# Starting the second mixer's steps one tile earlier beside a graph hop on Trainium2

### What does this kernel compute?

```python
def _gnn_layer(x, row, col, W, b, g, beta):
    neigh = x[col]
    agg = jax.ops.segment_sum(neigh, row, num_segments=n)
    ...
    h = (x + agg / deg) @ W.T + b
    ...                                  # layer norm hn
    return jax.nn.silu(hn)

# _L1_mix_ref
q = jax.nn.elu(q) + 1.0
k = jax.nn.elu(k) + 1.0
kv = jnp.einsum('nshd,nshm->nhmd', k, v)
ksum = jnp.sum(k, axis=1)
z = 1.0 / (jnp.einsum('nlhd,nhd->nlh', q, ksum) + EPS_ATTN)
t = jnp.einsum('nlhd,nhmd,nlh->nlhm', q, kv, z).reshape(n, f, c)
x1 = layer_norm(t + x, ln1_g, ln1_b)
h = jax.nn.gelu(jnp.einsum('nfc,oc->nfo', x1, W1) + b1, approximate=False)
y = jnp.einsum('nfc,oc->nfo', h, W2) + b2
return layer_norm(y + x1, ln2_g, ln2_b)

# reference
xn = _layernorm(x, axis=-1)
x = x + _L1_gnn_ref(xn, edge_index, ...) + _L1_mix_ref(xn[None], ...)[0]
x = x + _L1_ffn_ref(_layernorm(x, axis=-1)[None], ...)[0]
```

### What was edited?

ACT and DVE advance the mixer by two steps from tile 1 on, where it was tile 2. TensorE does steps 1 and 2 of the first batch directly behind chunk (0,2); what was step 1 behind (1,2) is now step 3 there, and every later step comes two places sooner than it did, at both of the places of each tile (behind the thirteenth matmul and at the end). The waits for the keys' sums and the weights move along with the first step. No work is added or taken away, and no other line differs.

```diff
         def mixer_steps(m):
 
-            return 0 if m < 2 else 2
+            return 0 if m < 1 else 2
...
                 if (m, half) == (1, 1):
                     gnn_lin(NB - 1)
-                if (m, half) == (1, 2):
+                if (m, half) == (0, 2):
                     pe.wait_ge(S("m2_kvbd"), 2)
                     pe.wait_ge(S("L1b_weights"), 32)
+                    advance(steps, 2)
                 if (m >= 2 and half != 1) or (m, half) == (1, 2):
                     advance(steps)
```

### Where does the old version spend its time?

How to read it: one execution, slowest core, us unless ns; L and a number is a source line. 1 busy time by engine, 2 the same in 40 slices (tenths; PEclk the granted TensorE clock), 3 DMA queues, 4 the chain that set the end, 5 groups by cost and what they waited for, 6 DMA issues and landing times.

```text
span 3032.9 us, 31894 instructions
## 1 busy us (share of the span) xinstructions
PE 2555.4 (84%) x12390; PEld 2166.3 (71%) x12390; DVE 1101.6 (36%) x2580; ACT 424.4 (14%) x752; POOL 1544.9 (51%) x1067
## 2 busy tenths in 40 slices
PE   0068876998987899999997699769999999898698
PEld 0057775777766688888886588758888887777476
DVE  4088875224224140000112311154443645555422
ACT  0001101111111100000000233310001321212222
POOL 2367767777777777677776777777300000000000
PEclk9996766999999999999998799979999999999799
DMA  9976664445443476667665453355534333232000
GB/s 360 349 231 175 184 202 82 73 56 90 68 73 43 60 202 149 149 149 158 148 152 107 119 161 122 111 102 115 115 106 119 111 107 105 85 106 64 32 18 26
DMA packets 238698, 377.67 MB, mean 125 GB/s; under 512 B 142657, under 2 KB 161994, under 8 KB 228426
## 3 DMA queue, kind: packets, MB, share of 16 engines
q1 hardware_dynamic: 99658, 297.06, 32.2%
q0 software_dynamic: 138912, 78.86, 17.4%
HBM read 366.03 MB, written 97.03 MB: 153 GB/s over the span
## 4 chain that ended last, share of the span: by engine, by line
PE 53%; POOL 20%; DVE 9%; issue 7%; DMA 5%; another core or an unknown queue 3%; ACT 2%; SPq 1%; POOLq 0%; DVEq 0%; ACTq 0%
PE PS L953 25%; POOL weight_cells L510 18%; PE PS L1046 7%; PE PS L772 4%; PE PS L760 4%; PE PS L1122 3%; DMA weight_cells<-wts,addr 3%; PE PS L1006 2%; PE PS L1014 2%; PE PS L922 2%; DMA big<-in_L_experts,weight_row 1%; PE PS L780 1%; PE PS L753 1%; POOL expert_results L551 1%
## 5 line engine op out<-in xcount | busy, mean ns | idle before, releaser
L953 PE MATMUL PS<-big,hid 125*125 125x256 f32 x3750 | 823.1, 380 | 0.5 <-ACT big L699 0.5
L510 POOL DMA_INDIRECT weight_cells<-wts,addr x416 | 667.9, 1606 | 304.7 <-issue 149.3
L953 PEld LDWEIGHTS PS<-big,hid 125*125 125x125 f32 x3750 | 703.0, 188 | 109.5 <-ACT big L699 1.3
L510 POOL DMA_INDIRECT count_cells<-cnt,addr x416 | 666.9, 1603 | 216.7 <-issue 139.5
L884 PE MATMUL PS<-hid,big 128*128 128x32 f32 x832 | 142.0, 342 | 188.1 <-DMA cols<-in_L_cols 102.9
L922 PE MATMUL PS<-big,hid 125*125 125x256 f32 x1250 | 284.2, 387 | 8.5 <-DMA hid<-weight_cells 8.2
L884 PEld LDWEIGHTS PS<-hid,big 128*128 128x128 f32 x832 | 142.0, 268 | 191.1 <-DMA cols<-in_L_cols 103.1
L922 PEld LDWEIGHTS PS<-big,hid 125*125 125x125 f32 x1250 | 239.5, 193 | 45.8 <-issue 8.3
L1046 PE MATMUL PS<-big,hid 125*125 125x257 f32 x630 | 144.9, 383 | 0.3 <-DVE big L1562 0.2
L1046 PE MATMUL PS<-big,pT 125*125 125x257 f32 x620 | 140.9, 380 | 0.3 <-DVE big L1565 0.3
L1006 PE MATMUL PS<-hid,big 128*128 128x128 f32 x1024 | 128.6, 280 | 9.2 <-DMA big<-in_L_experts,weight_row 9.2
(11 more groups left out here) (285 smaller groups left out, 3015.1 us busy)
## 6 DMA issues: line engine op xcount, KB each, us to landing
hid<-weight_cells SPq DMA_DIRECT2D x100, 500.0 KB, 3.6
weight_cells<-big POOLq DMA_DIRECT2D x25, 1562.5 KB, 38.5
count_cells<-zero_strip SPq DMA_DIRECT2D x25, 1562.5 KB
hid<-weight_cells SPq DMA_DIRECT2D x125, 312.5 KB, 2.9
hid<-weight_cells SPq DMA_DIRECT2D x50, 562.5 KB, 3.9
big<-keys SPq DMA_DIRECT2D x26, 1024.0 KB, 4.7
hid<-count_cells SPq DMA_DIRECT2D x50, 500.0 KB, 3.5
hid<-count_cells SPq DMA_DIRECT2D x63, 312.5 KB, 2.9
```

What stands on the lines that cost most here:

```text
L510: g.indirect_dma_start(to, bass.IndirectOffsetOnAxis(ap=addr[:, j:j + 1], axis=0), value[:, j:j + 1], None, compute_op=ALU.add).then_inc(S ...
L953: ins = T.matmul(bank(HB0 + q % HBN)[0:TP, 0:D], ring(k % RING, CHW)[0:TP, (d - lo) * TP:(d - lo + 1) * TP], HOP_IN[h][:, d, 0:D], start=( ...
```

### How fast was the old version?

| | |
|---|---|
| median of three runs | 3034.29 us (3033.76 to 3043.82) |
| profiled execution, its time and span | 3034.62 us, span 3032.9 us |
| PE busy | 2555.4 us (84%) |
| DVE busy | 1101.6 us (36%) |
| ACT busy | 424.4 us (14%) |
| hop 4's matmuls and what lies between them | about 2399 to 2808 us of the span |
| of it 2432 to 2530 us: PE busy, granted clock | 98.00 of 98.00 us, 1.00 |
| 2530 to 2630 us | 86.25 of 100.00 us, 0.91 |
| 2630 to 2730 us | 94.32 of 100.00 us, 0.98 |
| 2730 to 2782 us | 45.21 of 52.00 us, 0.90 |
| 2808 to 2839 us | 4.42 of 31.00 us, 0.55 |

### What was predicted before the run?

TensorE bounds hop 4's first half, then shares the bound with the in-order VectorE and ScalarE chain. Gains of 4.6 us at the end and 9.5 us from collisions sum to 14 us; a little taken off gives 3021 us, range 3012 to 3030.

### What happened to the run time?

The kernel now needs 0.56% less time.

The changed kernel takes 3021.82 us (median of six runs, 3014.53 to 3025.66), the kernel before 3037.28 us over its six runs. The ratio is 0.9944 (95% interval 0.9929 to 0.9959), so 0.56% faster, about 17 us (the two medians lie 15.5 us apart). The profiled execution was the fastest of the six (3014.53 us, span 3012.8 us, 20.1 us under the span before). Of these 20.1 us, 1.25 lie ahead of hop 4 and 0.92 behind it, where nothing was changed; 17.93 us lie between the hop's first matmul and the product that follows it (428.35 us before, 410.42 after).

What follows compares the result with a forecast made beforehand.

Steps and rivals of the forecast that it cites:

- the wait of 8.18 us: Hop 4, ahead of a query projection: put down to step 9 and the affine stage in one tile; becomes about 3.7 us.
- start: Start of the mixer in hop 4: a new wait of 1.3 us, where projection follows transposes at once.
- second batch's x1: Second batch in hop 4, ahead of its transposes of x1: a wait of 3.9 us after the change.
- third batch's projection: Third batch's query projection in hop 4: the wait of 8.18 us becomes about 3.7, as one with the stats stage shows.
- third batch's phi behind the affine stage: Third batch's attention products in hop 4: the 4.69 us wait moves here from the fifth batch.
- fourth batch's x1: Fourth batch in hop 4, ahead of its transposes of x1: the wait of 3.75 us falls to under 1.
- fifth batch's x1: Fifth batch in hop 4, ahead of its transposes of x1: a new wait of 1.9 us.
- the waits of 2.39 and 3.69: Hop 4, third batch's transposes of x1 and fifth batch's projection: both vanish, the 3.69 because it now meets the mean stage.
- phi behind the stats stage: Fifth batch's attention products in hop 4: about 2.8 us of wait is kept after the 4.69 moves to the third.
- the clock: Products behind waits in hop 4 run at a lower granted clock: about 13 us lost before; waits with clock losses 39, then 29.5.
- The tail: TensorE's wait for VectorE behind hop 4: shrinks from 20 us to about 17; with products now lying earlier, 4.6 us gained.
- The other side: Whole kernel: new collisions and the back-to-back start cost about as much as the old ones, 3036 us; slower by over 0.5%: 0.04.

### Why was the prediction right, and which terms were too small?

In the hop, TensorE does the matmuls of 25 tiles and between them the steps of the mixer's five batches: transposes, query projection, attention products, transposes of x1, hidden and second product. VectorE and ScalarE do their share of the same steps (among them ScalarE's copy of the transposes, VectorE's phi, which the attention products need, and step 9, the mixer's output norm), and in the same in-order streams the stages of the hop's own norm: stats, affine with ScalarE's silu, summed, last_norm and mean. The tail is TensorE's wait for VectorE behind the hop.

**The main cause.** The kernel became 0.56% faster (ratio 0.9944, 0.9929 to 0.9959) because the shift by one tile changed which stage of the hop's norm stands between two mixer steps in the in-order streams of VectorE and ScalarE. With the same instructions TensorE's waits inside the hop fell from 27.47 to 18.46 us, its work there ran at a higher granted clock (380.88 to 375.79 us), and the wait for VectorE behind the hop fell from 20.00 to 16.17 us. Together that is 17.93 us of the 20.1 us between the two profiled executions; the medians of six lie 15.5 us apart. With the early start kept, but the fifth batch and the end of the hop put back, the ratio to the kernel before was 0.9966 (0.9953 to 0.9978), and 11.6 of the 17.9 us stayed, 1.98 us of waits, 3.84 us of tail and half a microsecond of work short of the whole. So about two thirds come from the first four batches and the freed projection of the fifth, one third from the fifth batch's other steps and the end.

**The largest wait was one of order on ScalarE.** The prediction put the wait of 8.18 us down to step 9 and the affine stage falling into one tile. In the kernel before, ScalarE's copy of the next batch's transposes stood behind a silu that waited 10.71 us for VectorE. With this copy alone put ahead of the silu in the kernel before, that wait went to zero, no other wait grew, and the kernel was faster by 0.45% (ratio 0.9955, 0.9940 to 0.9970). This one moved instruction gives most of what the whole change gives (0.9944), and by their times the two cannot be told apart. The two together were not tried. The change had instead put a stats stage behind that step 9. In the changed kernel ScalarE's copy (L568) stands behind the square root of that stage, which waits 8.43 us for VectorE. Timeline of ScalarE:

```profile
2559.92 0.30 ACT L563 ACTIVATE std_mix<-mv_mix,eps 125x5 f32<-125x5 f32 x1 [13.23 <-DVE mv_mix L1153]
2568.64 0.30 ACT L563 ACTIVATE std_gnn<-mv_gnn,eps 125x5 f32<-125x5 f32 x1 [8.43 <-DVE mv_gnn L1629]
2568.85 1.19 ACT L568 ACTIVATE aT<-PS 128x1250 f32<-128x1250 f32 x1
```

TensorE's wait of 3.70 us was left, as the wait of the same kind in the kernel before (3.69 us) had forecast.

**The changed partners, one by one.** Forecast and measured, in us: start 1.3 and 1.37; second batch's x1 3.9 and 3.75; third batch's projection 3.7 and 3.70; third batch's phi behind the affine stage 4.7 and 4.69; fourth batch's x1 under 1 and 0.66; fifth batch's x1 1.9 and 2.23; the waits of 2.39 and 3.69 vanish, as forecast. One missed by more than half a microsecond: phi behind the stats stage, about 2.8 forecast, 1.60 measured. The timeline of ScalarE in the changed kernel, between VectorE's stats (done at 2723.2 us) and its phi (2726.11 us):

```profile
2723.22 0.30 ACT L563 ACTIVATE std_gnn<-mv_gnn,eps 125x5 f32<-125x5 f32 x1 [6.69 <-DVE mv_gnn L1629]
2723.54 1.28 ACT L599 ACT_TABLE_LOAD   x1
2724.83 1.25 ACT L599 ACTIVATE b<-b 128x1250 f32<-128x1250 f32 x1
```

There is one table load, for the exp, and none ahead of the square root. The prediction does not say how its 2.8 was made up; a second load of 1.28 us would account for the 1.2 us between forecast and measurement. The Trainium skill, page "ScalarE: Activation LUTs", section "What ACT_TABLE_LOAD costs", gives about 1.28 us for the load itself, and the trace agrees (1.28); it adds about 1.38 us of draining for each switch, which does not appear here: the exp starts 1.29 us after the load does, right behind a square root that ended 0.02 us ahead of the load. The measurement decides.

**The step that was mis-sized: the clock.** The prediction added to the waits the time that TensorE loses at a lower granted clock behind them. It took this loss as about 13 us before, and that holds: the products and hop matmuls right behind seven waits took 13.2 us more than the same ones elsewhere. For after it kept nearly the same price per wait, and so saved only 2.5 us; measured are 5.1. In the changed kernel a wait of 4.69 us was followed by attention products and hop matmuls 1.5 us longer than elsewhere (3.2 us before), and a wait of 1.60 us by attention products 0.1 us longer. The sum of the prediction was 14 us, the profiled pair shows 17.9 in the hop. The difference is this term (2.6), the phi wait (1.2) and about 0.4 at the end (4.6 forecast; the tail fell by 3.83, and the wait of 1.13 us ahead of the fifth batch's hidden product went), less some 0.3 us of small terms. That the predicted 3021 us came so close to the median of 3021.82 us is in part luck: the gain was larger than forecast, and the kernel before measured 3037.28 us over six runs, 3 us more than the 3034.29 from which the sum was taken off. The likeliest band, within 0.5%, was missed on the side of faster, and narrowly: the interval of the ratio (0.41% to 0.71% faster) reaches across 0.5%.

**The tail.** The prediction said that step 9 ahead of tile 23's stages takes the tail from 20 to about 17 us; it went to 16.17. With only this step moved back to the last tile on VectorE and ScalarE, in the changed kernel, the wait behind the hop was 24.32 us and the kernel about 8 us slower than the changed one (ratio to before 0.9972, 0.9962 to 0.9982). VectorE idled 8.32 us for the hop's tile 23 there and then had step 9, 11 us, still to do. In the changed kernel it does step 9 in that idle time and adds tile 23 only 3 us later (2784.54 for 2781.56 us). So the amount of VectorE's work did not set the tail, its order against the last two hop tiles did.

**The other side.** Slower, by collisions that cost as much as the old ones, did not come. The new waits were real (1.37, 4.69 and 2.23 us, and 0.57 more on the second batch's x1, 8.9 in all), against 17.87 us of waits by which old ones shrank or went (4.48, 2.39, 3.09, 3.69, 3.09 and 1.13).

### What carries over to other kernels?

Where one engine interleaves two streams of work and its partners execute in order, write down for each product that it waits for what stands ahead of its producer in the producer's own stream; shifting one stream against the other, or moving one short instruction ahead of one that waits for a third engine, changes the time without changing any work. Count the collisions at every period: here the stages of the hop's norm repeat every 5 tiles and the mixer's steps every 4.5, so each batch met another stage, and a new partner has to be priced as well as the old one removed. Work of the engine that finishes last belongs into its idle time ahead of the last pieces that it waits for, not behind them.

### What did the runs show of the hardware?

The same wait had different prices in granted clock. A wait of 2.39 us in the kernel before was followed by a granted clock of 0.81 over 9 us and by hop matmuls of 7.33 us. The same wait of 2.40 us, in the kernel before with one copy of ScalarE moved, which took away a wait of 8.18 us some 40 us ahead of it, was followed by 1.00 and 5.79 us. A wait of 3.70 us was followed by a projection of 6.18 us in the changed kernel, and of 7.55 us in the kernel that only differs from it from tile 18 on, at the same place. And in the fifth batch a wait of 2.23 us in the changed kernel was followed by transposes of 2.35 and hop matmuls of 6.37 us, one of 2.21 us in the kernel that differs from it only on VectorE and ScalarE from tile 23 on, was followed by 1.29 and 5.79 us. Timelines of TensorE, the changed kernel and then that one:

```profile
2748.38 2.35 PE L753 MATMUL PS<-ident,b 125*128 125x125 f32 x10 [2.23 <-DVE b L1170]
2750.52 6.37 PE L953 MATMUL PS<-big,hid 125*125 125x256 f32 x26
```

```profile
2749.97 1.29 PE L753 MATMUL PS<-ident,b 125*128 125x125 f32 x10 [2.21 <-DVE b L1170]
2751.09 5.79 PE L953 MATMUL PS<-big,hid 125*125 125x256 f32 x26
```

So the clock that follows a wait is not a function of this wait's length alone: between about 2 and 4 us these runs show anything from no loss to 3 us. What decides it was not isolated. Since the last two pairs differ with the same instructions, the first pair does not show that the earlier wait made the difference. Over the whole hop these differences nearly cancel: TensorE's work took 375.79 us in the changed kernel and 376.32 and 375.70 us in the other two. The 0.81 lies between the two levels, 1.2 and 2.4 GHz (0.5 and 1.0 of the granted clock). The Trainium skill, page "TensorE: Matmul & The Clock Gate", section "Part 1: The HAM clock gate (the "warmup" mystery)", says that how many matmuls run slow at a kernel's start varies from run to run of one and the same kernel; what the traces here show behind equal waits (6.18 and 7.55 us, 2.35 and 1.29 us) is a variation of the same kind.
